# Flamingo block on one core: the last context's sums by DMA round trip, tokens in two halves, and high and low operands side by side in the sorted expert units

**Profiler page.** How to read it: one execution, slowest core, us unless ns; L and a number is a source line. 1 busy time by engine, 2 the same in 40 slices (tenths; PEclk the granted TensorE clock), 3 DMA queues, 4 the chain that set the end, 5 groups by cost and what they waited for, 6 DMA issues and landing times.

```text
span 687.2 us, 14199 instructions
## 1 busy us (share of the span) xinstructions
PE 649.0 (94%) x4656; PEld 382.2 (56%) x4656; DVE 543.4 (79%) x962; ACT 445.6 (65%) x539; POOL 418.3 (61%) x489
## 2 busy tenths in 40 slices
PE   3788999998999999999999999999999999898995
PEld 2645555555555655555545654565456444555995
DVE  5976979895979798988888898979897969473445
ACT  2406777776586867676767667676767676575454
POOL 7479554888358754776478636863586975443003
PEclk9959999999999999999999999999999999998899
DMA  9336071343527251816090718161815120012012
GB/s 243 56 105 71 12 72 48 97 70 34 59 58 106 57 60 43 121 44 73 28 137 27 91 27 129 35 91 27 120 45 137 29 46 28 0 41 58 2 42 59
DMA packets 81978, 45.18 MB, mean 66 GB/s; under 512 B 65058, under 2 KB 75362, under 8 KB 81946
## 3 DMA queue, kind: packets, MB, share of 16 engines
q1 hardware_dynamic: 80936, 43.85, 37.3%
q0 software_dynamic: 448, 0.80, 0.4%
q10 hardware_dynamic: 562, 0.10, 0.1%
HBM read 28.73 MB, written 2.52 MB: 45 GB/s over the span
## 4 chain that ended last, share of the span: by engine, by line
PE 69%; DVE 7%; POOL 7%; issue 6%; DMA 5%; ACT 3%; POOLq 0%; SPq 0%; DVEq 0%; ACTq 0%
PE S L1448 25%; PE A L1468 24%; PE X L1507 10%; DVE PP L1105 2%; DMA zTh<-z_hi 2%; DMA raw<-ctx_dram 1%; DVE mx L1171 1%; PE X L1517 1%; DVE st L965 1%; PE A L1392 1%; DMA early<-xs_scratch 1%; POOL xs_scratch L703 1%; POOL z_lo L533 1%; PE X L1533 1%; PE X L1534 1%
## 5 line engine op out<-in xcount | busy, mean ns | idle before, releaser
L812 ACT ACTIVATE S<-S,mb 125x896 f32<-125x896 f32 x192 | 187.6, 977 | 161.2 <-PE S L1448 159.0
L1105 DVE TENSOR_TENSOR PP<-S,PP 125x896 f16<-125x896 f32 x192 | 208.3, 1085 | 55.8 <-ACT PP L817 55.8
L1171 DVE TENSOR_REDUCE mx<-X 128x1 f32<-128x500 f32 x336 | 215.6, 671 | 26.6 <-PE X L1507 20.6
L1468 PE MATMUL A<-PP,z_hi 125*128 125x448 f16 x768 | 208.8, 353 | 0.1
L817 ACT ACTIVATE PP<-S 125x896 f16<-125x896 f32 x192 | 175.7, 915 | 5.6
L1507 PE MATMUL X<-zTh,qh 128*128 128x500 f16 x336 | 130.3, 393 | 12.3 <-DVE mx L1171 7.9
L1468 PE MATMUL A<-PP,z_lo 125*128 125x448 f16 x384 | 124.0, 354 | 0.0
L1468 PEld LDWEIGHTS A<-PP,z_hi 125*128 125x128 f16 x768 | 75.2, 98 | 70.8 <-issue 0.9
L1448 PE MATMUL S<-qh,zTh 128*128 128x448 f16 x384 | 104.9, 355 | 2.5 <-DVE PP L1105 2.5
L1448 PE MATMUL S<-qh,zTl 128*128 128x448 f16 x384 | 104.4, 354 | 0.0
L1448 PE MATMUL S<-ql,zTh 128*128 128x448 f16 x384 | 104.4, 353 | 0.0
(11 more groups left out here) (259 smaller groups left out, 939.4 us busy)
## 6 DMA issues: line engine op xcount, KB each, us to landing
raw<-ctx_dram SPq DMA_DIRECT2D x14, 750.0 KB
Rb<-r_scratch SPq DMA_DIRECT2D x15, 448.0 KB, 3.6
wst<-in_w_dram SPq DMA_DIRECT2D x16, 256.0 KB
w<-in_w_dram SPq DMA_DIRECT2D x8, 256.0 KB
raw<-ctx_dram SPq DMA_DIRECT2D x2, 672.0 KB
early<-in_Wkv_dram SPq DMA_DIRECT2D x2, 512.0 KB, 9.8
xs_scratch<-Wo_s SPq DMA_DIRECT2D x1, 784.0 KB, 5.8
ys_scratch<-raw SPq DMA_DIRECT2D x3, 224.0 KB, 2.5
```

The lines of the kernel that those rows point to most:

```text
L812: act.activation(s, s, ACT.Exp, bias=mb[:, p, c:c + 1]).then_inc(e_done, 1)
L1105: dve.tensor_tensor(Pl[:, k, :].rearrange("p (a r) -> p a r", a=2), S[0:CK, 2 * (c % 2):2 * (c % 2) + 2, 0:HR], Ph[:, k, :].rearrange("p ( ...
L1171: dve.reduce_max(mx4[:, np_].rearrange("q k t -> q (k t)")[:, j:j + 1], X[:, j % 2, 0:KB], AX).then_inc(mx_red, 1)
L1468: ins = mm(A[:, a, 0:HR], z[:, p, c, :], q[:, k, a * HR:(a + 1) * HR], start=(c == 0 and n < 2), stop=(c == NC - 1 and n >= 4))
```

**Starting point.**

| quantity | value |
|---|---|
| median of 3 runs | 689.22 us (686.95 to 690.19) |
| profiled execution | 688.98 us, span 687.2 us |
| busy: TensorE, VectorE, ScalarE, GpSimd | 649.0, 543.4, 445.6, 418.3 us |
| granted TensorE clock, whole span | 0.972 |
| granted TensorE clock, 590 to 600 us | 0.84 |
| granted TensorE clock, 630 to 640 us | 0.55 |
| TensorE busy, 640 to 670 us | 30.00 us |

**Task.**

```python
q = ln(layernorm(x)) @ Wq; k, v = split(ln(ctx) @ Wkv)          # x (16,56,128), ctx (16,1500,128)
k, v = [null_k; k], [null_v; v]
attn = softmax(q * scale @ k.T)                                  # per head
x = x + tanh(g_xattn) * ln(concat_heads(attn @ v) @ Wo)
t = layernorm(x)
e = argmax(t @ wr + br)                                          # 8 experts
h = gelu(t @ w1[e] + b1[e])                                      # 128 -> 512
x = x + tanh(g_ffn) * (h @ w2[e] + b2[e])                        # 512 -> 128
```

**Patch.** For the last context, the softmax total no longer goes through TensorE (`totals`, `shares`): it takes the path of the other contexts, out of row 0 of `Af` by DMA, a reciprocal on VectorE, and back by two DMAs as a row broadcast to all partitions (`Rb`); GpSimd then multiplies (`an_times`) and makes the low half (`an_low`), between its new `low` steps. The DMA transpose of the sorted tokens is issued as two halves. In the sorted units, the high and low tokens (and in `down` the high and low weights) stand side by side as one wider moving operand, so a group of three matmuls becomes two; the two halves land in different columns of PSUM, VectorE adds them (`whole`, `empty`), and GpSimd makes the low half (`low`). The token transposes, the router's matmuls and the loading of the expert registers (`choose`) move to other chunks.

```diff
-        U_Y, U_TOK = 3, 7
+        U_Y, U_TOK = 6, 10
 # SyncE
-            sp.dma_start_transpose(xsT, xs_dram[:, :]).then_inc(xs_in, 16)
+            for h in range(2):
+                rows_ = slice(h * NS // 2, (h + 1) * NS // 2)
+                sp.dma_start_transpose(xsT[:, :, rows_], xs_dram[rows_, :]).then_inc(xs_in[h], 16)
+            sp.wait_ge(a_copied, b)
+            sp.wait_ge(a2_copied, b)
+            sp.wait_ge(tot_done, b - 1)
+            sp.dma_start(S7[:, :], Af[0:1, :].rearrange("o (r t) -> o r t", t=RT)).then_inc(s7_in, 16)
+            sp.wait_ge(r_done, b)
+            sp.dma_start(r_dram[0, :].rearrange("(r t) -> r t", t=RT), R7[:, :]).then_inc(r_out, 16)
+            sp.wait_ge(r_out, 16 * b)
+            sp.wait_ge(an_done, b - 1)
+            sp.dma_start(Rb[:, :], r_dram[0:1, :].partition_broadcast(128)).then_inc(rb_in, 16)
 # GpSimd
+            total(b - 1, 1)
+            def an_times():
+                pool.tensor_tensor(An[:, :, :], Af[:, :].rearrange("d (h n) -> d h n", n=NQ),
+                                   Rb[:, :].rearrange("d (h n) -> d h n", n=NQ), ALU.mult).then_inc(div_done, 1)
+            def an_low():
+                pool.wait_ge(anh_done, 1)
+                pool.tensor_tensor(Anl[:, :, 1, :], An[:, :, :], Anh[:, :, 1, :], ALU.subtract).then_inc(an_done, 1)
+            def low(u):
+                pool.wait_ge(gh_done, u + 1)
+                if u >= 4:
+                    pool.wait_ge(ye_ready, u - 3)
+                pool.tensor_tensor(gl[:, u % 4, 0:FC * TT], hs[u % 4], gh[:, u % 4, 0:FC * TT],
+                                   ALU.subtract).then_inc(low_done, 1)
+            for u in range(NU):
+                low(u)
+                if u == U_Y - 2:
+                    wait_ge(rb_in, 16 * B)
+                    an_times()
+                if u == U_Y - 1:
+                    an_low()
+                if u in (U_Y + 3, U_Y + 4):
+                    root(u - U_Y - 1)
 # ScalarE, hidden(u)
-                s, n = S[:, u % 4, 0:FC * TT], u + 1
-                act.wait_ge(h_ready, n)
+                s, n = hs[u % 4] if u < NU else S[:, (u - NU) % 4, 0:FC * TT], u + 1
+                act.wait_ge(hs_done, n) if u < NU else act.wait_ge(h_ready, n)
 ...
+                if u == U_Y:
+                    act.wait_ge(div_done, 1)
+                    act.activation(Anh[:, :, 1, :], An[:, :, :], ACT.Copy).then_inc(anh_done, 1)
 # VectorE
-                    if f["dispatch"] and c == 0:
+                    if f["dispatch"] and c == 1:
                         route(0, ND, oneh[:, 0:ND, :])
 ...
+            def whole(u):
+                halves = S[:, 2 * (u % 2):2 * (u % 2) + 2, 0:FC * TT].rearrange("p b (f a n) -> p b f n a", f=2, a=2)
+                dve.wait_ge(h_ready, u + 1)
+                if u >= 4:
+                    dve.wait_ge(low_done, u - 3)
+                dve.tensor_reduce(hs[u % 4].rearrange("p (b f n) -> p b f n", b=2, f=2), halves, AX,
+                                  ALU.add).then_inc(hs_done, 1)
 ...
             def empty(g):
-                dve.tensor_copy(ysl[:, 4 * g:4 * g + n, :].rearrange("p j d -> p (j d)"),
-                                bank[:, 0:n * D]).then_inc(ev_done, 1)
+                y = Y_BANKS[g % 3].rearrange("p (u a d) -> p u d a", a=2, d=D)
+                dve.wait_ge(ye_ready, 2 * g + 2)
+                dve.tensor_reduce(ysl[:, 2 * g:2 * g + 2, :], y, AX, ALU.add).then_inc(ev_done, 1)
             for u in range(NU):
-                low(u)
+                whole(u)
                 if u == 1:
-                    divide(0)
-                    divide(1)
+                    reciprocals(B - 1)
 ...
+                if u >= 5 and u % 2 == 1:
+                    empty((u - 5) // 2)
 # TensorE, chunks of the last two contexts
-                    if f["tokens"] and c == 10:
+                    if f["tokens"] and c == 11:
                         pe.wait_ge(y_done, B - 2)
                         transpose_tokens(1, 0, GT, X[:, 1])
                         transpose_tokens(2, GT, ND, X[:, 0])
-                    if f["tokens"] and c == 11:
+                    if f["dispatch"] and c == 0:
                         route(4, 0, ND)
+                    if f["dispatch"] and c == 9:
+                        choose()
 # TensorE, sorted units
             def up(u, at):
-                if u < 4:
+                if u < 2:
                     pe.wait_ge(lo_done, NC * B)
                 else:
-                    pe.wait_ge(gl_done, u - 3)
+                    pe.wait_ge(hs_done, u - 1)
 ...
                 for f in range(FC):
-                    mm(o, wh_v[:, ws], xh, start=True, stop=False)
-                    mm(o, wh_v[:, ws], xl, start=False, stop=False)
-                    ins = mm(o, wl_v[:, ws], xh, start=False, stop=True)
+                    o = S[:, 2 * (u % 2) + f // 2, (f % 2) * 2 * TT:(f % 2 + 1) * 2 * TT]
+                    ws = bass.ds(at + f * 128, 128)
+                    mm(o, wa_v[:, 0, ws], x2, start=True, stop=False)
+                    ins = mm(o[:, 0:TT], wa_v[:, 1, ws], x2[:, 0, :], start=False, stop=True)
             def down(u, at):
 ...
+                if u >= 6 and u % 2 == 0:
+                    pe.wait_ge(ev_done, g - 2)
+                pe.wait_ge(low_done, u + 1)
                 for f in range(FC):
                     gs, ws = slice(f * TT, (f + 1) * TT), bass.ds(at + F + f * D, D)
-                    mm(y, gh[:, u % 4, gs], wh_v[:, ws], start=False, stop=False)
-                    mm(y, gh[:, u % 4, gs], wl_v[:, ws], start=False, stop=False)
-                    ins = mm(y, gl[:, u % 4, gs], wh_v[:, ws], start=False, stop=(f == FC - 1))
+                    if f == FC - 1:
+                        mm(y[:, 0:D], sel, b2hl[:, :], start=False, stop=False)
+                        mm(y[:, 0:D], gl[:, u % 4, gs], wa_v[:, 0, ws], start=False, stop=False)
+                    ins = mm(y, gh[:, u % 4, gs], wa_v[:, :, ws], start=(f == 0), stop=(f == FC - 1))
+                    if f < FC - 1:
+                        mm(y[:, 0:D], gl[:, u % 4, gs], wa_v[:, 0, ws], start=False, stop=False)
 ...
-            pe.wait_ge(xs_in, 16)
+            pe.wait_ge(xs_in[0], 16)
             pe.wait_ge(wsplit, 2 * E)
             up(0, at[0])
-            totals()
             up(1, at[1])
-            shares()
+            up(2, at[2])
             for u in range(NU):
-                if u + 2 < NU:
-                    up(u + 2, at[u + 2])
+                if u + 3 == NU // 2:
+                    pe.wait_ge(xs_in[1], 16)
+                if u + 3 < NU:
+                    up(u + 3, at[u + 3])
 ...
                 down(u, at[u])
                 if u == U_Y:
                     project(B, 1)
```

More of the change, by code:

```diff
@@ L137, in gated_cross_attention_moe_kernel @@
         xT = sb("xT", [D, NTOK])
-        xTh = sb("xTh", [D, NTOK], fp16)
-        xTl = sb("xTl", [D, NTOK], fp16)
+        xTa = sb("xTa", [D, 2, NTOK], fp16)
+        xTh, xTl = xTa[:, 0], xTa[:, 1]
         wr_s = sb("wr_s", [D, E])
@@ L173, in gated_cross_attention_moe_kernel @@
         b1st = sb("b1st", [1, F])
-        onef = sb("onef", [1, 128])
-        wh = sb("wh", [128, E, 2, F], fp16)
-        wl = sb("wl", [128, E, 2, F], fp16)
+        wa = sb("wa", [128, 2, E, 2, F], fp16)
+        wh, wl = wa[:, 0], wa[:, 1]
         gate_w = sb("gate_w", [TT, 1])
@@ L183, in gated_cross_attention_moe_kernel @@
         gl = halfs(WkT).rearrange("p (k n) -> p k n", k=4)
+        hs = [v[:, :, :].rearrange("p h d -> p (h d)").bitcast(fp32)[:, i * FC * TT:(i + 1) * FC * TT]
+              for v in (Gh, Gl) for i in range(2)]
         selw = halfs(WvT)[0:TT, 0:NU * TT].rearrange("p (j n) -> p j n", n=TT)
@@ L293, in gated_cross_attention_moe_kernel @@
         xs_out = sem("xs_out")
-        xs_in = sem("xs_in")
+        xs_in = [sem("xs_in_first"), sem("xs_in_second")]
         ys_out = sem("ys_out")
@@ L297, in gated_cross_attention_moe_kernel @@
         h_ready = sem("h_ready")
+        hs_done = sem("hs_done")
         gf_done = sem("gf_done")
@@ L300, in gated_cross_attention_moe_kernel @@
         gl_done = sem("gl_done")
+        low_done = sem("low_done")
         ye_ready = sem("ye_ready")
@@ L359, in iterate @@
                 body(b, b % 2, flags(b))
[L361 to L362 removed]
+        Y_BANKS = (A[0:TT, 0, :], A[0:TT, 1, :], X[0:TT, 0, :])
         Y_LAST = (A[0:TT, 1, 0:D], X[0:TT, 0, 0:D])
@@ L476, in _ @@
                 js = slice(4 * g, min(4 * g + 4, NU))
-                sp.wait_ge(ev_done, g + 1)
+                sp.wait_ge(ev_done, min(2 * g + 2, NU // 2))
                 sp.dma_start(ys_v[:, js, :], ysl[:, js, :]).then_inc(ys_out, 16)
@@ L562, in split_expert @@
                 hi, lo = (v[:, e2 // 2].rearrange("p a f -> p (a f)") if isinstance(e2, int) else
-                          v[:, :, :, :].rearrange("p e a f -> p (e a f)")[:, bass.ds(e2 * F, 2 * F)] for v in (wh, wl))
```

(154 more changed lines are left out.)

36 lines of the change are left out of this document (5 added, 31 removed).

**Estimate beforehand.** The prediction took TensorE to bound the kernel where the change acts; 9.5 + 5 + 6 - 4 - 3 - 1 = 12.5 us off the end of the sorted units, all reaching the end, gave 677 us, range 671 to 684.

**Outcome.** The edit saved 1.2% of the run time.

The changed kernel takes 680.75 us (median of 4 runs, 677.87 to 681.32) against 688.09 us beside it: ratio 0.9882, 95% interval 0.9841 to 0.9923, so about 8 us or 1.2% faster. The profiled execution has a span of 678.0 us (687.2 us before).

A forecast was written before the change was run, and what follows sets the result against it.

The forecast's parts named there:

- Totals off TensorE: Before the sorted units on TensorE: without the last context's softmax totals and shares, nearly 9.5 us go.
- Earlier attention and tokens: Before the first sorted up: later token transposes hide waiting and slow clock, routing comes earlier; units start about 5 us sooner.
- Two matmuls instead of three: In the sorted units on TensorE: a unit falls from 2.0 to about 1.55 us, 6 us over 14 units.
- Waits around the last tile: Around the last tile, at the end of the sorted units: an allowance of 1 us lost to waits.
- GpSimd's work between its units: In GpSimd's sorted units: the last context's multiplication and low half, plus a wait on ScalarE, stall about 4 us.
- The pipeline's start: Before the first sorted down: a longer pipeline and ScalarE's table load at the start delay it by about 3 us.
- What follows the last empty: From the last empty through scratch, gather and output to the end: 18 us, which stays unchanged.

**Why the direction was right and the gain forecast too large.**

The forecast was 677 us, 12 us off; measured were 680.75 us, 7.3 us off the median beside it. Up to the first sorted down step the forecast added up to 9.5 + 5 - 3 = 11.5 us, and 12.5 us came. From there to the last emptying of the sorted results on VectorE (the last empty) it was 6 - 4 - 1 = 1 us of gain, and 5.3 us were lost. That half of the sum failed. All stretches below are read from one profiled execution of each kernel.

- **Main cause of the gain.** In the kernel before, the softmax totals of the last context kept TensorE off the sorted units: the first down started 11.79 us behind the first up, much of it at a granted clock of 0.55 (630 to 640 us), and in the changed kernel 5.04 us. Leaving these totals (and their reciprocal) out of the kernel before, and dividing by those of the context before, took the time to 678.48 us (ratio 0.9888, 0.9868 to 0.9908), about as much as the whole change gave.
- **Totals off TensorE, forecast 9.5 us: right in mechanism, somewhat large.** Alone they were worth 7.7 us by the ratio, 7.8 us of the stretch from the end of attention to the end of the program (58.5 to 50.7 us), and 8.6 us between the first up and the first down (11.79 to 3.20 us).
- **Earlier attention and tokens, forecast 5 us: right in size, and only in part by the order of the routing.** The stretch up to the first up became 5.8 us shorter. With the token transposes and the router's matmuls back in their old chunks, attention took 2.3 us of that back. Another 1.7 us was slow clock behind a wait of 2.11 us, which the kernel before met in its profile and that run did not. The last 1.8 us was a gap in front of the first up that stayed closed: the first half of the tokens was there when attention ended, and the registers had been loaded; which of the two counts was not tried. By all runs, putting the routing back cost about 4.8 us, with wide intervals (ratio 0.9952, 0.9921 to 0.9983, against 0.9882, 0.9841 to 0.9923).
- **Two matmuls instead of three, forecast 6 us: mis-sized.** The pace of a free unit was forecast well (1.55 us; 1.5 us measured, 2.2 us with three matmuls in the same kernel), but a unit was hardly ever free. (VectorE's addition of the halves was put at 1.1 us from a row of 671 ns for 500 elements; in proportion that row gives 1.2 us, and 1.09 us was measured.) With three matmuls put back, the stretch from the end of attention to the end grew by 1.4 us, from 54.8 to 56.1 us; by all runs the cost was 3.2 us, with intervals that overlap. The step that failed is multiplying the pace by 14 units: waits for GpSimd, VectorE and the last tile's tokens took up what TensorE saved, and right behind the 48 matmuls of the last context's projection a unit takes 1.3 us in either form.
- **Waits around the last tile, forecast 1 us: mis-sized, and the costliest miss in the profiles.** The change puts the last tile's first up steps in front of the last sorted downs, and they waited 3.28 us for that tile's tokens, which followed the last sorted units through ScalarE's queue; then TensorE ran at 0.50 of its clock from 654 to 658 us. With these steps behind the sorted units, and the last empty ahead of the last tile's first low on VectorE, the stretch from the end of attention to the end fell from 54.8 to 50.5 us: 4.3 us. Moving the steps alone gave 2.6 us, since VectorE's queue held the last empty behind a low that waited 2.06 us. By all runs these gains are not shown: the ratio to the kernel before is 0.9871 (0.9827 to 0.9915) with both moves, 0.9905 (0.9884 to 0.9926) with the steps alone and 0.9882 (0.9841 to 0.9923) without, and the slow clock, which is part of the 4.3 us, differs between executions: with GpSimd's work cut, the stretch behind the same wait took 1.1 us less at a granted clock of 0.67 instead of 0.54. The sorted units had become earlier by 14 us at the first down, while the last tile's tokens were ready 7.7 us earlier (their low half starts at 653.39 us, 661.11 us before): a chain with slack before had none now. Putting the tokens' copies ahead of those sorted units in ScalarE's queue was not tried.
- **GpSimd's work between its units, forecast 4 us: too much.** With 15 of 16 heads of it left out, the stretch from the first down to the last tile's first up fell by 1.6 us. VectorE and ScalarE work ahead meanwhile, and GpSimd, with 1.04 us for a low, catches up. That the forecast charged 4 us here was luck for its total: it hid part of what the units did not give.
- **The pipeline's start, forecast 3 us: 1.8 us.** First up to first down takes 5.04 us, and 3.20 us in the kernel before without totals.
- **What follows the last empty, forecast as 18 us unchanged: right.** 18.4 us before, 18.0 us after. So what the sorted units lose or gain reaches the end in full.

In sum, 12.5 us were gained up to the first down, of which 5.3 us went again between the first down and the last empty. In the profiles the 4.3 us of the last tile explain most of that and GpSimd's work 1.6 us; these two may overlap, and what VectorE's wait of 3.90 us for the last context's projection and the longer path cost was not separated.

**What to carry to other kernels.**

When work is brought forward on the bounding engine, look at what its queue contains next: a step placed ahead to fill a gap becomes a wait in front of useful work as soon as its inputs come by a chain that was not brought forward as far. Price a cheaper unit by what the next engine's queue lets through, and not by its own pace times the count: here 0.7 us a unit, nearly 10 us over 14 units, gave 1.4 us in the profile. And where a wait is moved, check the queues of the engines behind it, since an in-order step there can hide half of the gain.

**What the runs showed of the hardware.**

- The same wait of TensorE can cost twice or not. Behind 2.11 us the score matmuls of the kernel before ran at about half pace (pairs 0.75 us apart, granted clock 0.59 from 597 to 601 us), and with the routing put back behind the same 2.11 us they ran at full pace (0.38 us, granted clock 1.00 from 596 to 600 us). Behind 3.28 us the up matmuls stood 0.09 us apart in the changed kernel (granted clock 0.50 from 654 to 658 us), and with GpSimd's work cut they began 0.05 us apart (granted clock 0.65 from 650 to 654 us: the slow pace set in 1.4 us behind the first of them). The Trainium skill (TensorE: Matmul & The Clock Gate, Part 1) says that the clock has two levels and that where it changes varies from run to run, as the monitor keeps its own rhythm; these four executions agree.
- In the kernel before, the same 25 matmuls take 2.0 us in a sorted unit and 1.3 us in a unit of the last tile (VectorE's lows stand 2.02 us and 1.32 us apart, with TensorE busy throughout). The sorted ones take their weights at an address from a register, and that this is the reason was only argued, not tried. It cannot be a fixed price: behind the spreading of the totals sorted units too took 1.32 us at first (one up starts at 641.56 us, the next at 642.88 us), and then 2.0 us, with register addresses throughout:

```profile
642.88 0.21 PE L1620 MATMUL S<-early,wh 128*128 128x112 f16 x1
...
644.33 0.22 PE L1620 MATMUL S<-early,wh 128*128 128x112 f16 x1
...
646.32 0.22 PE L1620 MATMUL S<-early,wh 128*128 128x112 f16 x1
```
